# Moving small steps of a routed attention layer from VectorE to GpSimd

**Profile.** The page is one execution under the profiler, slowest core; times in us unless marked ns, Lnnn a source line. Parts: engine busy times, 40 slices in busy tenths (PEclk is TensorE's granted clock), DMA queues, the critical chain, the costliest instruction groups (busy, mean ns, idle before and its releaser), DMA issues.

```text
span 1300.3 us, 20911 instructions
## 1 busy us (share of the span) xinstructions
PE 1086.2 (84%) x6007; PEld 403.5 (31%) x6007; DVE 992.3 (76%) x2429; ACT 790.4 (61%) x1670; POOL 539.1 (41%) x677
## 2 busy tenths in 40 slices
PE   4978887298998898998998898898998889778882
PEld 3745544022222122222222222222222224334431
DVE  7557775088999889999999999999898923655563
ACT  2422332114887788888887888888887885234331
POOL 6414432221143353453443443443543233645565
PEclk9567787556999999999999999999999999899896
DMA  5000000413413413423323324324324030554540
GB/s 153 7 0 1 0 0 0 97 33 68 99 47 72 99 44 83 96 54 83 95 56 80 93 58 84 87 58 84 92 53 102 7 116 17 192 180 126 150 123 13
DMA packets 101865, 94.27 MB, mean 72 GB/s; under 512 B 23101, under 2 KB 93182, under 8 KB 101768
## 3 DMA queue, kind: packets, MB, share of 16 engines
q1 hardware_dynamic: 94968, 80.19, 26.1%
q0 software_dynamic: 5504, 12.73, 2.8%
q10 hardware_dynamic: 1296, 0.20, 0.1%
HBM read 50.83 MB, written 42.92 MB: 72 GB/s over the span
## 4 chain that ended last, share of the span: by engine, by line
DVE 28%; PE 24%; POOL 14%; issue 10%; DMA 2%; SPq 2%; ACT 1%; POOLq 0%; ACTq 0%; DVEq 0%
DVE a_mx L1371 22%; PE ps_o L986 8%; PE ps_x L964 6%; POOL out L1522 5%; PE ps_s L971 3%; PE ps_m L929 2%; DMA ks<-stacks 2%; POOL a_qk L1212 1%; POOL a_parts L1221 1%; SPq L835 1%; PE ps_m L945 1%; POOL a_tnorm L1192 1%; POOL a_tnorm L1228 1%; POOL a_row L1225 1%; POOL a_tnorm L1217 1%
## 5 line engine op out<-in xcount | busy, mean ns | idle before, releaser
L1371 DVE TENSOR_REDUCE a_mx<-ps_x 128x1 f32<-128x512 f32 x1024 | 641.1, 682 | 86.6 <-PE ps_x L964 82.6
L1056 ACT ACTIVATE a_prob<-ps_s 128x512 f32<-128x512 f32 x1024 | 543.5, 604 | 87.6 <-PE ps_s L971 81.3
L964 PE MATMUL ps_x<-ks,a_qs 48*128 48x512 bf16 x1024 | 350.3, 405 | 73.9 <-DVE a_mx L1371 47.5
L971 PE MATMUL ps_s<-a_qs,ks 50*128 50x512 bf16 x1024 | 333.2, 391 | 21.2 <-ACT a_prob L1056 21.1
L986 PE MATMUL ps_o<-a_prob,vaug 128*32 128x512 f32 x2048 | 277.6, 614 | 0.0
L964 PEld LDWEIGHTS ps_x<-ks,a_qs 48*128 48x128 bf16 x1024 | 76.3, 95 | 395.7 <-DVE a_mx L1371 321.7
L1522 POOL DMA_INDIRECT out<-vaug,e_ids x76 | 84.6, 1113 | 21.7 <-issue 21.4
L971 PEld LDWEIGHTS ps_s<-a_qs,ks 50*128 50x128 bf16 x1024 | 74.3, 94 | 55.9 <-ACT a_prob L1056 52.8
L1145 POOL DMA_INDIRECT rows<-a_row,a_pos_i x64 | 64.3, 1005 | 58.0 <-DVE a_pos_i L1342 31.4
L1133 POOL CAST a_mx_parts<-a_mx 128x32 bf16<-128x32 f32 x32 | 6.6, 205 | 190.1 <-DVE a_mx L1371 190.1
L1155 POOL TENSOR_SCALAR a_vareps<-a_mv 128x4 f32<-128x4 f32 x16 | 3.2, 199 | 157.1 <-DVE a_mv L1281 157.1
(11 more groups left out here) (241 smaller groups left out, 1574.4 us busy)
## 6 DMA issues: line engine op xcount, KB each, us to landing
stacks<-a_parts SPq DMA_DIRECT2D x192, 128.0 KB, 2.4
a_qs<-stacks SPq DMA_DIRECT2D x64, 192.0 KB, 4.6
ks<-stacks SPq DMA_DIRECT2D x64, 192.0 KB, 5.0
x_tok<-rows SPq DMA_DIRECT2D x19, 520.0 KB, 3.9
rows<-a_prob SPq DMA_DIRECT2D x7, 520.0 KB, 5.3
a_qk<-in_L_ffn_W SPq DMA_DIRECT2D x13, 256.0 KB
a_z<-in_L_ffn_W SPq DMA_DIRECT2D x7, 256.0 KB
a_z_t<-in_L_ffn_W SPq DMA_DIRECT2D x6, 256.0 KB
```

What stands on the lines that cost most here:

```text
L964: pe.matmul(ps_x[:, bank(i + 1, n), :], qs[1 - r][own, pair, qt * P:(qt + 1) * P], ks[1 - r][own, pair, :], start=True, stop=True).then_in ...
L971: pe.matmul(ps_s[:, bank(i, n), :], ks[r][own, pair, kt * P:(kt + 1) * P], qs[r][own, pair, :], start=True, stop=True).then_inc(qk_mm, 1)
L1056: act.activation(prob[:, (s // 2) % RING, u % 4, :], ps_s[:, bank(i, u), :], ACT.Exp, scale=SCALE).then_inc(exp_done, EXP_STEP)
L1371: dve.tensor_reduce(mx[:, half, col:col + 1], ps_x[:, bank(i + 1, n), :], AX.X, ALU.max)\
```

**Timings so far.**

| | us |
|---|---|
| median of three runs (1300.44 to 1307.12) | 1306.74 |
| the profiled execution | 1302.08 |
| its span | 1300.3 |
| VectorE busy in it | 992.3 (76%) |
| TensorE busy | 1086.2 (84%) |
| ScalarE busy | 790.4 (61%) |
| GpSimd busy | 539.1 (41%) |

**Task.**

```python
def _L0_ffn_ref(src, ...):
    q, k, v = ...                                    # 16 heads of 8
    probs = jax.nn.softmax(scores * scale, axis=-1)
    attn = jnp.einsum('bhqk,bkhd->bqhd', probs, v).reshape(B, T, D_MODEL) @ Wo + bo
    x = _layer_norm(src + attn, ln1_g, ln1_b)
    keys = (x @ router_w + router_b)[..., 0]
    expert_idx = jnp.remainder(jnp.floor(keys).astype(jnp.int32), N_EXPERTS)
    ff_out = ...                                     # each token's own expert, 128 -> 512 -> 128
    return _layer_norm(x + ff_out, ln2_g, ln2_b)
x = x + _L0_attn_ref(_layernorm(x), ...)
x = x + _L0_ffn_ref(_layernorm(x), ...)
```

**Modification.** Three groups of small steps go from VectorE to GpSimd, and the router's integer steps are put elsewhere on VectorE.

- Both norms: `bn_aggr` is gone. GpSimd makes mean and variance from the halves that `bn_stats` gives, in eight instructions of four elements a partition (`mean_and_variance`), in place of L1155, and of L1184 and L1185.
- Router: GpSimd halves the product seven times by adding (64, 32, ... 1 columns of four tiles) and adds the bias.
- Place: the mask, two adds over the experts and the cast stand in `scatter`, in front of the indirect DMAs.
- The integer steps stand ahead of units 59 to 63, one ahead of each (`route_at`); before, at slots 27 to 31, one ahead of two units.

```diff
-    ROUTE = 25
+    ROUTE = 59
...
+            def mean_and_variance(st, step, n, mean_out, sign, var_out):
+                a, b = st[:, :, 1], st[:, :, 4]
+                pool.tensor_tensor(halves[:, 0, :], a, b, ALU.add).then_inc(step, 1)
+                pool.tensor_tensor(halves[:, 1, :], a, b, ALU.subtract).then_inc(step, 1)
+                pool.tensor_tensor(halves[:, 2, :], st[:, :, 2], st[:, :, 5], ALU.add).then_inc(step, 1)
+                pool.wait_ge(step, n + 3)
+                passed()
+                pool.tensor_tensor(halves[:, 3, :], halves[:, 1, :], halves[:, 1, :], ALU.mult).then_inc(step, 1)
+                pool.tensor_scalar(halves[:, 2, :], halves[:, 2, :], 1.0 / D, EPS, ALU.mult, ALU.add).then_inc(step, 1)
+                pool.tensor_scalar(mean_out, halves[:, 0, :], 0.5 * sign, 0.0, ALU.mult, ALU.add).then_inc(step, 1)
+                pool.wait_ge(step, n + 5)
+                passed()
+                pool.tensor_scalar(halves[:, 3, :], halves[:, 3, :], 0.25, 0.0, ALU.mult, ALU.add).then_inc(step, 1)
+                pool.wait_ge(step, n + 7)
+                passed()
+                pool.tensor_tensor(var_out, halves[:, 2, :], halves[:, 3, :], ALU.add).then_inc(step, 1)
...
             def scatter(b):
+                pool.wait_ge(place_step, b + 1)
+                wait(pool, scattered, 16 * T * b)
+                passed()
+                pool.tensor_tensor(place[:], place[:], hot[:, T:2 * T, :], ALU.mult).then_inc(spot_step, 1)
...
+                pool.tensor_tensor(place[:, :, 0:2], place[:, :, 0:2], place[:, :, 2:4], ALU.add).then_inc(spot_step, 1)
...
+                pool.tensor_copy(pos_i[:], spot[:]).then_inc(pos_done, 1)
                 pool.wait_ge(pos_done, b + 1)
...
-                    wait(pool, mean_done, T * (i + 3))
+                    wait(pool, stat_done, T * (i + 3))
                     passed()
-                    pool.tensor_scalar(vareps[:], mv[:, :, 1], EPS, 1.0, ALU.add, ALU.mult).then_inc(vareps_done, 1)
+                    mean_and_variance(stats, mean_step, MEAN_STEPS * (i + 2), mean[:], 1.0, vareps[:])
...
-                    wait(pool, mean2_done, T * i)
-                    wait(pool, keys_done, i - 1)
+                    wait(pool, stat2_done, T * i)
                     passed()
-                    pool.tensor_scalar(vareps2[:], mv2[:, :, 1], EPS, 1.0, ALU.add, ALU.mult).then_inc(vareps2_done, 1)
-                    pool.tensor_scalar(shift2[:], mv2[:, :, 0], -1.0, 0.0, ALU.mult, ALU.add).then_inc(vareps2_done, 1)
+                    mean_and_variance(stats2, mean2_step, MEAN_STEPS * (i - 1), shift2[:], -1.0, vareps2[:])
...
+                    n = 9 * (i - 1) + 1
+                    for k in range(7):
+                        half = D >> k + 1
...
+                        pool.tensor_tensor(tnorm[:, :, 0:half] if half > 1 else route[:, 0, :].rearrange("p (t a) -> p t a", a=1),
+                                           tnorm[:, :, 0:half], tnorm[:, :, half:2 * half], ALU.add).then_inc(key_step, 1)
+                    pool.wait_ge(key_step, n + 7)
+                    passed()
+                    pool.tensor_scalar(route[:, 1, :], route[:, 0, :], router_b[:, 0:1], None, ALU.add).then_inc(key_step, 1)
...
+            def route_at(i, u):
+                n = 3 * (i - 1)
+                if u == ROUTE:
+                    dve.wait_ge(key_step, 9 * i)
+                    dve.tensor_copy(route_i[:, 0, :], route[:, 1, :]).then_inc(route_step, 1)
+                if u == ROUTE + 1:
+                    dve.wait_ge(route_step, n + 1)
...
-                    if s == slot_of("vg") + 3 and on(i, 2):
-                        for t in range(T):
-                            dve.bn_aggr(mv[:, t, :], stats[:, t, :]).then_inc(mean_done, 1)
...
-                    if s == slot_of("wo") + 3 and on(i, -1):
-                        for t in range(T):
-                            dve.bn_aggr(mv2[:, t, :], stats2[:, t, :]).then_inc(mean2_done, 1)
-                    n = 5 * (i - 1)
-                    if s == ROUTE and on(i, -1):
-                        dve.wait_ge(kprod_done, i)
-                        dve.tensor_reduce(route[:, 0, :], tnorm[:], AX.X, ALU.add).then_inc(route_step, 1)
...
-                        wait(dve, scattered, 16 * T * (i - 2))
+                        wait(dve, pos_done, i - 2)
...
-                    if on(i, 1):
-                        for n in (2 * s, 2 * s + 1):
+                    for n in (2 * s, 2 * s + 1):
+                        if on(i, -1):
+                            route_at(i, n)
+                        if on(i, 1):
```

More of the change, by code:

```diff
@@ L691, in attention_program @@
         stats = sb("stats", [P, T, 6])
-        mv = sb("mv", [P, T, 2])
+        mean = sb("mean", [P, T])
         vareps = sb("vareps", [P, T])
@@ L792, in attention_program @@
         CONSTS = 10
+        MEAN_STEPS = 8
         STACKS = 4 * 16
@@ L1139, in scatter @@
             def scatter(b):
+                pool.wait_ge(place_step, b + 1)
+                wait(pool, scattered, 16 * T * b)
+                passed()
+                pool.tensor_tensor(place[:], place[:], hot[:, T:2 * T, :], ALU.mult).then_inc(spot_step, 1)
+                pool.wait_ge(spot_step, 3 * b + 1)
+                passed()
+                pool.tensor_tensor(place[:, :, 0:2], place[:, :, 0:2], place[:, :, 2:4], ALU.add).then_inc(spot_step, 1)
+                pool.wait_ge(spot_step, 3 * b + 2)
+                passed()
+                pool.tensor_tensor(spot[:].rearrange("p (t a) -> p t a", a=1), place[:, :, 0:1], place[:, :, 1:2], ALU.add)                    .then_inc(spot_step, 1)
+                pool.wait_ge(spot_step, 3 * b + 3)
+                passed()
+                pool.tensor_copy(pos_i[:], spot[:]).then_inc(pos_done, 1)
                 pool.wait_ge(pos_done, b + 1)
@@ L1159, in body @@
                     passed()
-                    pool.tensor_tensor(z[:], x_tok[:, tokens(i + 2), :], spread(mv[:, :, 0]), ALU.subtract).then_inc(z_done, 1)
-                    wait(pool, vareps_done, i + 3)
+                    pool.tensor_tensor(z[:], x_tok[:, tokens(i + 2), :], spread(mean[:]), ALU.subtract).then_inc(z_done, 1)
+                    wait(pool, mean_step, MEAN_STEPS * (i + 3))
                     passed()
@@ L1227, in body @@
                     passed()
-                    pool.tensor_tensor(tnorm[:], row[:, :, 0:D], bcast_rows(rw), ALU.mult).then_inc(kprod_done, 1)
+                    pool.tensor_tensor(tnorm[:], row[:, :, 0:D], bcast_rows(rw), ALU.mult).then_inc(key_step, 1)
+                    n = 9 * (i - 1) + 1
+                    for k in range(7):
+                        half = D >> k + 1
+                        if k:
+                            pool.wait_ge(key_step, n + k)
+                        else:
+                            pool.wait_ge(key_step, n)
+                            wait(pool, keys_done, i - 1)
+                        passed()
+                        pool.tensor_tensor(tnorm[:, :, 0:half] if half > 1 else route[:, 0, :].rearrange("p (t a) -> p t a", a=1),
+                                           tnorm[:, :, 0:half], tnorm[:, :, half:2 * half], ALU.add).then_inc(key_step, 1)
+                    pool.wait_ge(key_step, n + 7)
+                    passed()
+                    pool.tensor_scalar(route[:, 1, :], route[:, 0, :], router_b[:, 0:1], None, ALU.add).then_inc(key_step, 1)
                     pool.wait_ge(res_done, 2 * i)
@@ L1266, in normalise_stack @@
                                   ALU.mult).then_inc(misc_free, 1)
+            def route_at(i, u):
[5 more added lines that the diff above has]
+                    dve.wait_ge(route_step, n + 1)
+                    dve.tensor_tensor(route[:, 2, :], route_i[:, 0, :], route[:, 1, :], ALU.is_gt).then_inc(route_step, 1)
+                if u == ROUTE + 2:
+                    dve.wait_ge(route_step, n + 2)
+                    dve.tensor_tensor(route_i[:, 1, :], route_i[:, 0, :], route[:, 2, :], ALU.subtract).then_inc(route_step, 1)
+                if u == ROUTE + 3:
+                    dve.wait_ge(route_step, n + 3)
+                    dve.tensor_scalar(route_i[:, 2, :], route_i[:, 1, :], E - 1, None, ALU.bitwise_and).then_inc(keys_done, 1)
+                if u == ROUTE + 4:
+                    dve.wait_ge(keys_done, i)
+                    dve.tensor_tensor(hot[:, T:2 * T, :], route_i[:, 2, :].rearrange("p (t a) -> p t a", a=1)
+                                      .broadcast_to([P, T, E]), e_iota[:], ALU.is_equal).then_inc(hot_done, 1)
             def body(i, r):
@@ L1292, in body @@
                         dve.wait_ge(misc_free, used(i, "wo"))
[L1293 removed]
+                        wait(dve, mean2_step, MEAN_STEPS * (i - 1))
                         for t in range(T):
                             dve.bn_stats(stats2[:, t, :], r_in[:, t, :]).then_inc(stat2_done, 1)
[L1296 to L1298 removed]
@@ L1307, in body @@
```

(12 more changed lines are left out.)

38 lines of the change are left out of this document (8 added, 30 removed).

**Predicted.** Two loops from the second norm's statistics through GpSimd, to VectorE or the ks reload, bound the rounds. -8.3 - 5.2 - 1.3 + 1.4 + 4.5 = -8.9 us gives 1293.2, scaled to 1298; range 1288 to 1309.

**After the run.** Faster: a run takes 1.4% less time than it did.

On one chip, against the kernel before, ten runs each, the changed kernel took 0.9855 of its time, interval 0.9806 to 0.9903. So it is faster, in the direction of the forecast, but by 1.45% where 0.68% was forecast. Like those further on, this ratio counts only the runs that lie within 1.5% of the fastest of their kernel, here four of the changed kernel's ten, so it leans on its shortest executions. The medians of all ten are 1295.43 and 1305.44 us, -0.77%. Two later comparisons gave 0.9921 (0.9806 to 1.0036) and 0.9963 (0.9941 to 0.9986). The medians of all runs of this study (34 and 94) are 1295.80 and 1302.85 us: -0.54%; drawing both sets again 10,000 times leaves the middle 95% between -0.79% and -0.45%. The gain is there; its size in the first comparison was not the lasting one.

A forecast was written before the change was run, and what follows sets the result against it.

The forecast's parts named there:

- What bounds the round: Thirteen rounds of 49.28 us: two loops from the second norm's statistics through GpSimd, one by VectorE, one by ks reload.
- their cover: Time hiding the moved steps: GpSimd's idle 4.73 us, about 1.3 left; 2.1 us between the router's value and unit 59.
- What is late next: Second norm's statistics to next first weight load: ks transfer limits the gain, 0.85 in nine rounds, 0.15 in four, 8.3 us.
- the first loop: In each round: second norm's statistics, GpSimd, ScalarE, TensorE, VectorE's run to the next such statistics.
- The spread: Ahead of the attention stage: the sum stood on one profiled execution of 1302.08 us; forecast difference there 0.
- From the first load to S: First weight load to end of second norm's statistics: VectorE 0.61 us lighter, 0.4 a round taken, 5.2 in thirteen.
- Fill: Ahead of the rounds: nothing covers the first norm, about 0.9 us from statistics to subtraction becomes 2.3, +1.4.
- Tail: After the last maxima: nothing hides the second norm (+1.15) and the router's sum (+3.3); together +4.5 us.
- the reload pins the round: Rival, thirteen rounds: spill and reload after GpSimd's work set the length, +0.7 us, 1307; chance 0.20.
- all of VectorE's saving arrives: Rival, thirteen rounds: the reload moves along, 1.45 us won in each, 14.5 in all, 1292; chance 0.10.
- GpSimd closing the loop: Rival, statistics to power on GpSimd: each 0.1 us more costs 1.3 over thirteen rounds, 1316; chance 0.12.
- The shared port: Rival, VectorE's two-input integer steps wait for GpSimd's adds at units 60 to 63: 1 us a round, 1311; chance 0.03.

The follow-up runs named there:

- e4: The changed kernel with the place's mask, sum over experts and cast given back to VectorE at slots 4 to 6; median 1296.22 us.
- e2: The changed kernel with both norms' aggregation (bn_aggr) given back to VectorE; median 1303.07 us.
- e6: The changed kernel, but VectorE sums the router's product and adds the bias in the two rounds without maxima; 1293.41 us, 0.9886 of before.
- e1: The changed kernel run again, nothing edited; 1294.51 us, ratio to before 0.9921.
- e5: The changed kernel with three more chained GpSimd instructions (1.14 us) between the second norm's statistics and the power; 1322.80 us, 1.0148 of before.
- e3: The changed kernel with the router's reduction and bias add given back to VectorE, ahead of units 50 and 52; median 1291.35 us.
- e13: The combined kernel with GpSimd's two copies into the row moved into its idle time ahead of q and k's last part; 1288.28 us.
- the reordered ones: Kernels with a new GpSimd order after the second norm: q and k ahead of gamma, beta, product and sums; 1289.56 us on the changed kernel alone.
- e7: The changed kernel with a new GpSimd order: q and k first, then gamma, beta, product, sums, copies last; 1289.56 us, 0.9809 of before.
- e9: The kernel before with only GpSimd's order changed: q and k ahead of gamma, beta and product, copies last; 1312.84 us, 1.0098 of before.
- the combined kernel: The changed kernel with q and k first on GpSimd, VectorE's sum in rounds without maxima, and its bn_aggr at first and last norm; median 1286.94 us.
- e8: The combined kernel against the kernel before, first comparison; 1288.57 us, ratio 0.9911.
- e12: The combined kernel once more, nothing edited; 1285.36 us, 0.9804 of before.
- e14: The combined kernel once more, nothing edited; 1285.48 us, 0.9834 of before.
- e10: The changed kernel run again, nothing edited, beside the combined kernel; 1296.50 us, ratio to before 0.9963.
- e11: The combined kernel without the new order on GpSimd; 1294.55 us, 0.9929 of before.

**Why the prediction was right in direction and short in size.**

- *What bounds the round.* Right: the chain of the changed kernel still runs through GpSimd, ScalarE, TensorE and VectorE; the small steps cost what was worked out (2.33 for 2.45, 4.15 for 4.1, idle time left 1.22 for 1.3), and their cover held (e4). One reading was wrong and did no harm: unit 59 stands at 693.8 in the trace of before, not at 694.6, since two steps for a_attn (1.0 us) lie between it and 696.63; so the sum had a cover of 1.3, not 2.1.
- *What is late next: the step that failed.* It let the transfer of ks cap the gain from S to the first weight load, at 0.85 in nine rounds and 0.15 in four, together 8.3, as if a named releaser were a late one. This half of the round gained 11.5 over the thirteen (0.91 in an undisturbed one, 24.33 to 23.42), and in seven of the thirteen what ends it is the first loop: the maximum ends after the transfer has landed. As whole rounds the nine gained 11.7 where 9 x (0.85 + 0.4) = 11.3 was forecast; the four gained 6.2 (3.35, 1.14, 0.30, 1.36) where 4 x (0.15 + 0.4) = 2.2 was forecast. In the earlier trace rows the idle time ahead of 942.70 is 0.56, VectorE's own pitch; only 1.26 at 449.62 was a late transfer. 3.35 is that round, 51.61 us long at a granted clock of 0.59 behind the load (450 to 455 us): a disturbance of one execution, some 2.7 us, that the forecast took for the kernel.
- *The spread: a term put at nothing.* The sum stood against one execution and took its first stage as fixed. That stage varies by 24 us between profiles, whatever the kernel; it was 16.25 shorter in the first profile of the changed kernel, and the ratio of the first ten runs went with it. Their medians give -0.77%, so this stage, more than the rounds, made 1.45% of 0.68%. That the median of all runs, -0.54%, lies near the forecast is in part luck, since several terms missed in both directions.
- *From the first load to S.* 0.4 a round was taken for 0.61 of VectorE's work; an undisturbed round gained 0.23 here. The place's 0.32 gave nothing (e4); the aggregation's share and the 0.16 between S and the power made 0.29 (e2).
- *Fill.* +1.4 was forecast, -0.08 came. The term is there: from the statistics to the subtraction 0.98 us passed before (227.14 to 228.12) and 2.25 after (210.16 to 212.41). But the whole stretch takes 150.9 to 153.9 us in the profiles of the study, with the aggregation on either engine, so it can't be seen in it.
- *Tail.* Right: +4.07 for +4.5, of which the sum is 3.1 (e6). The further wait of 3.59 for e_rstd appears in some profiles (e1, e2, e5) and not in others (e3, e4, e6), with no lasting effect on the end that I can show.
- *The rivals.* That the reload pins the round was wrong for this change (seven of thirteen rounds have it ready) and came true in five rounds one step later (e13). That all of VectorE's saving arrives was wrong: an undisturbed round gained 1.17 of about 1.45. GpSimd closing the loop: e5 shows its price, 1.14 for 1.14 and more with the clock. The shared port had no price in the changed kernel (none of VectorE's integer steps grew), and 0.35 a round in the reordered ones (0.55 to 0.20).

**What to carry to other kernels.**

Move small steps to an idle engine only where something hides them, and give them back in the rounds that have no cover: here the same sum gains 0.88 us in a full round and costs 3.1 in the tail. A releaser that a trace names is a limit only if the wait is longer than the pitch of the work before it. Taking away what ties one engine to another's order (a reduction that waits for a product) also frees the order: the new order gains 0.26 an undisturbed round here (e7) and lost time on the kernel before (e9). Compare two executions stage by stage: a stage that the change doesn't touch can differ by more than the change is worth.

**What the runs showed of the hardware.**

A VectorE CAST of four elements takes 0.16 us alone, 0.55 when it starts during a GpSimd COPY of 0.61, ending with it (e7, 642.70 and 642.62), and 0.20 beside a GpSimd scalar step (e13). The Trainium skill (SBUF — State Buffer, Who interferes with whom) says that a cast can enter a mode that shares a pair of ports with GpSimd, and that the later one waits for the whole of the other; the trace agrees, 0.55 against 0.16.

In single rounds TensorE's granted clock drops to its lower level for a while, and the round is longer: by 1.0 us in e9 (50.3 for 49.3), by 1.3 in the combined kernel (48.77 for 47.47 in e8), by 3.3 in e1 (51.03 for 47.74, of which the late transfer is about 1.1). A wait of the weight loads for ks doesn't decide it: the lower clock came with waits of 1.26 (before), 1.41 (e8) and 1.70 us (e1), and not with 1.87 (the changed kernel, 1.00 from 671 to 676 us) and 2.68 (e4, 454 to 459 us). In e12 it came at a load that had waited 0.66 (0.66 from 549 to 554 us). What brings it on stays open.

The length of the first stage goes with the same clock. Its matmuls of one form (L258), from the trace of the kernel before with a window at each level, and from e4:

```profile
28.00:37.80 9.80, 8.63 (x76) 6.75 (x75) 9.77 (x55) 8.30 (x11) 8.38 (x8) 1.00 0.44 43
L258 PE MATMUL ps_g<-xhat,token_rep x16: 592/605/617, 29.9 to 34.0; 128*32 128x512 f32 x16
...
38.00:68.00 30.00, 29.64 (x137) 21.16 (x137) 12.26 (x26) 9.83 (x15) 10.51 (x42) 0.50 0.01 3
L258 PE MATMUL ps_g<-xhat,token_rep x40: 1060/1062/1063, 39.0 to 66.6; 128*32 128x512 f32 x40
```
```profile
L258 PE MATMUL ps_g<-xhat,token_rep x40: 1061/1062/1062, 30.3 to 58.6; 128*32 128x512 f32 x40
```

They take 592 to 617 ns at 1.00 and 1060 to 1063 at 0.50 (shortest, median and longest stand behind the count). In e4 all take the long time, though its windows show 1.00 there; its trace lists no change of the clock ahead of 94 us, so that 1.00 is no measurement. The mean of all 64 of them orders the sixteen profiles by the end of the stage: 719 ns where it ends at 206.7 to 207.2 us (the changed kernel, e1, e14), 833 at 213.4 (e3), 947 at 220.0 to 223.5 (before, e10, e11, e13), and 1062 at 225.7 to 231.1 (the other eight). One kernel can be in the first and in the last group (e14 and e12). Why the clock rises early in one execution and late in another stays open.
